# Whole attention: three PSUM banks in rotation for the scores and three for the maxima

## What was changed

The four score banks, two a head, become three that the fills of both heads take in turn. The two banks of the maxima, one a head, become three taken in turn. Bank numbers run through the four steps of a body (`bank`); 32 fills a step and 128 a body are no multiple of three, so `since` gives how many fills back the same bank was last filled (3, except for the first three fills of a body). The two pairs of semaphores of the scores, one a head, become one pair that counts both heads' fills in order. The order of instructions on every engine stays.

```diff
@@ -938,6 +938,7 @@
     MAXES = KT * GROUPS_Q * HEADS_PER_STEP
     PARTS = 8
     TURN_FIRST, TURN_SECOND = 11, 3
+    RING = 3
     CLEAR = EXPERTS * STRIDE // STEPS
     assert PAIRS == 1 << 3 and F % 2 == 0
     with ExitStack() as ctx:
@@ -958,8 +959,7 @@
         maxT = [sb(f"maxT{g}", [P, QC, HEADS_PER_STEP, HD], BF16) for g in range(GROUPS_Q)]
         weighed, sums, out = ([sb(f"{n}{i}", [P, BANK]) for i in range(2)] for n in ("weighed", "sums", "out"))
         zeros = sb("zeros", [P, D])
-        psS = [[ctx.enter_context(nc.psum_tensor(f"d_psS{a}{i}", [P, BANK], F32)) for i in range(2)] for a in range(2)]
-        psM = [ctx.enter_context(nc.psum_tensor(f"d_psM{i}", [P, BANK], F32)) for i in range(2)]
+        psS, psM = ([ctx.enter_context(nc.psum_tensor(f"d_ps{n}{i}", [P, BANK], F32)) for i in range(RING)] for n in "SM")
         psO = ctx.enter_context(nc.psum_tensor("d_psO", [P, BANK], F32))
         psT = ctx.enter_context(nc.psum_tensor("d_psT", [ROWS, TOK], BF16))
 
@@ -967,7 +967,7 @@
         loaded = [sem(f"loaded{s}") for s in range(SLOTS)]
         max_full, max_taken, raw_step, max_ready = sem("max_full"), sem("max_taken"), sem("raw_step"), sem("max_ready")
         max_turned, max_placed = sem("max_turned"), sem("max_placed")
-        s_full, exp_done = ([sem(f"{n}{a}") for a in range(2)] for n in ("s_full", "exp_done"))
+        s_full, exp_done = sem("s_full"), sem("exp_done")
         av_done, o_full, o_taken = sem("av_done"), sem("o_full"), sem("o_taken")
         inv_ready, o_ready = sem("inv_ready"), sem("o_ready")
         stored, cleared, carried = [sem(f"stored{i}") for i in range(2)], sem("cleared"), sem("carried")
@@ -978,6 +978,18 @@
             return slice(at, at + HD)
 
         CONSTS = GROUPS_Q + 4
+        PER_STEP = 2 * F
+        assert PER_STEP == MAXES
+        LONGEST = 5
+
+        def bank(p, n):
+
+            return (p * PER_STEP + n) % RING
+
+        def since(p, n):
+
+            local, around = p * PER_STEP + n, SLOTS * PER_STEP
+            return RING if local >= RING else next(d for d in range(1, LONGEST + 1) if (around + local - d) % around % RING == local % RING)
 
         with nc.Block() as block:
             @block.sync
@@ -1030,8 +1042,8 @@
                     f, a = divmod(n, HEADS_PER_STEP)
                     c, h = divmod(f, 2)
                     r = rows(p, a)
-                    pe.wait_ge(max_taken, s * MAXES + n + 1)
-                    pe.matmul(psM[a][:], Q[p // 2][r, c * P:(c + 1) * P], K[p // 2][r, h * BANK:(h + 1) * BANK],
+                    pe.wait_ge(max_taken, s * MAXES + n + 1 + LONGEST - since(p, n))
+                    pe.matmul(psM[bank(p, n)][:], Q[p // 2][r, c * P:(c + 1) * P], K[p // 2][r, h * BANK:(h + 1) * BANK],
                               start=True, stop=True, tile_position=(r.start, 0)).then_inc(max_full, 1)
 
                 def turn(s, g):
@@ -1046,23 +1058,22 @@
 
                 def minus_max(s, p, i, a):
 
-                    g, r = i // KT, rows(p, a)
-                    pe.wait_ge(exp_done[a], s * F + i + 1)
-                    pe.matmul(psS[a][i % 2][:], ones_b[r, :], maxQ[p // 2][r, g * BANK:(g + 1) * BANK],
+                    g, r, n = i // KT, rows(p, a), 2 * i + a
+                    pe.wait_ge(exp_done, s * PER_STEP + n + 1 + LONGEST - since(p, n))
+                    pe.matmul(psS[bank(p, n)][:], ones_b[r, :], maxQ[p // 2][r, g * BANK:(g + 1) * BANK],
                               start=True, stop=False, tile_position=(r.start, 0))
 
                 def scores(p, i, a):
 
                     g, kt = divmod(i, KT)
                     r = rows(p, a)
-                    pe.matmul(psS[a][i % 2][:], K[p // 2][r, kt * P:(kt + 1) * P], Q[p // 2][r, g * BANK:(g + 1) * BANK],
-                              start=False, stop=True, tile_position=(r.start, 0)).then_inc(s_full[a], 1)
+                    pe.matmul(psS[bank(p, 2 * i + a)][:], K[p // 2][r, kt * P:(kt + 1) * P], Q[p // 2][r, g * BANK:(g + 1) * BANK],
+                              start=False, stop=True, tile_position=(r.start, 0)).then_inc(s_full, 1)
 
                 def weigh(s, p, i):
 
                     g, kt = divmod(i, KT)
-                    for a in range(2):
-                        pe.wait_ge(exp_done[a], s * F + i + 3)
+                    pe.wait_ge(exp_done, s * PER_STEP + 2 * i + 2 + LONGEST)
                     if kt == 0:
                         pe.wait_ge(o_taken, s * GROUPS_Q + g + 1)
                     for at in range(4):
@@ -1146,9 +1157,10 @@
                 def step(s, p, nxt):
                     for i in range(F):
                         for a in range(2):
-                            act.wait_ge(s_full[a], s * F + i + 1)
+                            n = 2 * i + a
+                            act.wait_ge(s_full, s * PER_STEP + n + 1)
                             used(s, i, a)
-                            act.activation(probs[a][i % 2][:], psS[a][i % 2][:], ACT.Exp).then_inc(exp_done[a], 1)
+                            act.activation(probs[a][i % 2][:], psS[bank(p, n)][:], ACT.Exp).then_inc(exp_done, 1)
                         if i == KT:
                             take(s, p, 0)
                         if i == TURN_SECOND:
@@ -1159,8 +1171,7 @@
 
                 act.sem_inc(max_placed, 1)
                 act.sem_inc(o_taken, 1)
-                for a in range(2):
-                    act.sem_inc(exp_done[a], 2)
+                act.sem_inc(exp_done, LONGEST)
                 place(0, 0, 0)
                 with act.Fori(0, BODIES - 1) as it:
                     each_step(it, False, step)
@@ -1195,20 +1206,20 @@
                 dve.memset(sums[1][:], 1.0).then_inc(consts_set, 1)
                 dve.memset(zeros[:], 0.0).then_inc(consts_set, 1)
                 dve.wait_ge(consts_set, CONSTS)
-                dve.sem_inc(max_taken, 2)
-
-                def reduce(s, n):
+                dve.sem_inc(max_taken, LONGEST)
+
+                def reduce(s, p, n):
 
                     f, a = divmod(n, HEADS_PER_STEP)
                     c, h = divmod(f, 2)
                     g, c = divmod(c, QC)
                     dve.wait_ge(max_full, s * MAXES + n + 1)
-                    dve.tensor_reduce(raw[:, g, a, c, h:h + 1], psM[a][:], AX.X, ALU.max).then_inc(max_taken, 1)
+                    dve.tensor_reduce(raw[:, g, a, c, h:h + 1], psM[bank(p, n)][:], AX.X, ALU.max).then_inc(max_taken, 1)
 
                 def split(s, g):
 
                     base = 2 * (s * GROUPS_Q + g)
-                    dve.wait_ge(max_taken, s * MAXES + (g + 1) * (MAXES // 2) + 2)
+                    dve.wait_ge(max_taken, s * MAXES + (g + 1) * (MAXES // 2) + LONGEST)
                     dve.tensor_reduce(negmax[g][:], raw[:, g], AX.X, ALU.max, negate=True).then_inc(raw_step, 1)
                     dve.wait_ge(raw_step, base + 1)
                     dve.wait_ge(max_turned, s * GROUPS_Q + g + 1)
@@ -1229,15 +1240,15 @@
                 def step(s, p, nxt):
                     for i in range(F):
                         if nxt is not None:
-                            reduce(s + 1, 2 * i)
-                            reduce(s + 1, 2 * i + 1)
+                            reduce(s + 1, nxt, 2 * i)
+                            reduce(s + 1, nxt, 2 * i + 1)
                             if i % KT == KT - 1:
                                 split(s + 1, i // KT)
                         if 1 <= i <= PARTS:
                             invert(s - 1, (p - 1) % SLOTS, i - 1)
 
                 for n in range(MAXES):
-                    reduce(0, n)
+                    reduce(0, 0, n)
                     if n % (MAXES // 2) == MAXES // 2 - 1:
                         split(0, n // (MAXES // 2))
                 with dve.Fori(0, BODIES - 1) as it:
```

## What the kernel has to compute

```python
dots = jnp.einsum('bhqd,bhkd->bhqk', q, k) * SCALE
attn = jax.nn.softmax(dots, axis=-1)
out = jnp.einsum('bhqk,bhkd->bhqd', attn, v)
```

## Where the time went without the edit

| | |
|---|---|
| time, median of 3 | 3920.44 us (3915.73 to 3924.2) |
| the profiled execution | 3916.87 us, span 3915.1 us |
| mean granted TensorE clock | 0.934 of full speed |
| whole attention, first fill to the last | 1509.8 to 2145.6 us |
| TensorE busy in 1570 to 1650 us | 78.68 of 80.00 us, clock 1.00 |
| VectorE busy there | 52.79 of 80.00 us |
| ScalarE busy there | 42.92 of 80.00 us |
| clock in 1530 to 1570 us | 0.57 |
| reduction of a bank (`raw<-psM`) | 512 times, 686 ns |
| exponential (`p<-psS`) | 512 times, 595 ns |

### Its profile

The page is one execution under the profiler, slowest core; times in us unless marked ns, Lnnn a source line. Parts: engine busy times, 40 slices in busy tenths (PEclk is TensorE's granted clock), DMA queues, the critical chain, the costliest instruction groups (busy, mean ns, idle before and its releaser), DMA issues. The chain is left out here.

```text
span 3915.1 us, 48881 instructions
## 1 busy us (share of the span) xinstructions
PE 3467.5 (89%) x17344; PEld 1602.1 (41%) x17345; DVE 1159.6 (30%) x2148; ACT 954.5 (24%) x1970; POOL 403.1 (10%) x417
## 2 busy tenths in 40 slices
PE   6893999799999998999999799996899989999990
PEld 3452777544444443323233254442344434333440
DVE  4544666403021213666566230000000000000004
ACT  2221555311010200555555211110111111111110
POOL 1100111102020100000000013430000000000007
PEclk8996889899999996999999889997999999999995
DMA  4329877411010102121211501104746473767528
GB/s 138 116 91 213 179 166 167 151 42 70 0 70 11 38 16 59 32 68 50 73 50 58 196 1 61 50 23 179 293 158 230 155 294 126 264 242 268 204 91 257
DMA packets 239490, 484.62 MB, mean 124 GB/s; under 512 B 63543, under 2 KB 64359, under 8 KB 239308
## 3 DMA queue, kind: packets, MB, share of 16 engines
q1 hardware_dynamic: 226028, 452.11, 35.6%
q0 software_dynamic: 10240, 26.67, 2.1%
q10 hardware_dynamic: 3040, 3.44, 0.3%
HBM read 369.16 MB, written 122.92 MB: 126 GB/s over the span
## 5 line engine op out<-in xcount | busy, mean ns | idle before, releaser
L1206 DVE TENSOR_REDUCE d_raw<-d_psM 128x1 f32<-128x512 f32 x512 | 329.9, 686 | 238.5 <-PE d_psM L1034 238.5
L1034 PE MATMUL d_psM<-d_k,d_q 32*128 32x512 f32 x1024 | 367.3, 682 | 22.2 <-DMA d_v<-v 12.0
L1151 ACT ACTIVATE d_p<-d_psS 128x512 f32<-128x512 f32 x512 | 277.8, 595 | 250.6 <-PE d_psS L1058 249.5
L2308 DVE TENSOR_TENSOR g_h<-g_silu,g_psU 128x512 f32<-128x512 f32 x92 | 63.2, 687 | 749.5 <-PE g_psU L2149 439.4
L1071 PE MATMUL d_psO<-d_p,d_v 128*32 128x512 f32 x1024 | 271.8, 608 | 3.4 <-ACT d_p L1151 0.3
L1071 PE MATMUL d_psO<-d_p,d_ones 128*32 128x512 f32 x1024 | 271.7, 610 | 0.0
L1058 PE MATMUL d_psS<-d_q,d_k 32*128 32x512 f32 x1024 | 267.9, 601 | 0.0
L1596 PE MATMUL c_psM<-c_xnT,c_w 128*128 128x512 f32 x512 | 223.1, 598 | 3.7 <-ACT c_xnT L1446 3.7
L1605 PE MATMUL c_psA<-c_w,c_hT 128*128 128x512 f32 x512 | 220.4, 592 | 0.0
L2149 PE MATMUL g_psG<-g_wg,g_xT 128*128 128x512 f32 x480 | 219.3, 600 | 0.0
L2198 PE MATMUL g_psD<-g_wd,g_hT 128*128 128x512 f32 x480 | 217.5, 596 | 0.0
(11 more groups left out here) (246 smaller groups left out, 5239.4 us busy)
## 6 DMA issues: line engine op xcount, KB each, us to landing
g_wg<-L_ffn_wg SPq DMA_DIRECT2D x32, 2048.0 KB, 8.2
g_wu<-L_ffn_wu SPq DMA_DIRECT2D x32, 2048.0 KB, 11.8
g_wd<-L_ffn_wd SPq DMA_DIRECT2D x32, 2048.0 KB, 13.6
xbuf<-d_zeros SPq DMA_DIRECT2D x16, 1280.0 KB, 7.0
g_x<-xbuf SPq DMA_DIRECT2D x33, 512.0 KB, 10.2
out_e<-g_y SPq DMA_DIRECT2D x32, 512.0 KB, 10.0
b_kA<-k SPq DMA_DIRECT2D x64, 220.5 KB
k<-a_pieces SPq DMA_DIRECT2D x8, 1323.0 KB, 4.8
```

Of the source, the lines that this page charges most:

```text
L1034: pe.matmul(psM[a][:], Q[p // 2][r, c * P:(c + 1) * P], K[p // 2][r, h * BANK:(h + 1) * BANK], start=True, stop=True, tile_position=(r.sta ...
L1151: act.activation(probs[a][i % 2][:], psS[a][i % 2][:], ACT.Exp).then_inc(exp_done[a], 1)
L1206: dve.tensor_reduce(raw[:, g, a, c, h:h + 1], psM[a][:], AX.X, ALU.max).then_inc(max_taken, 1)
```

## On the chip

Faster: a run takes 0.75% less time than it did.

| | before | after |
|---|---|---|
| time, median of 4 | 3922.32 us (3915.73 to 3925.34) | 3892.03 us (3887.32 to 3896.76) |
| profiled execution | 3916.87 us, span 3915.1 us | 3891.23 us, span 3889.4 us |
| first fill of the maxima | 1509.78 us | 1507.63 us |
| first scores | 1556.33 us | 1541.03 us |
| last copy of `psO` starts | 2184.9 us | 2153.5 us |

The ratio is 0.9925, interval 0.9907 to 0.9943: faster by 30 us, between 22 and 36 us. The stage holds all of it: from the first fill to the last copy it took 2184.9 - 1509.78 = 675.1 us before and 2153.5 - 1507.63 = 645.9 us after, 29.2 us less. Outside the stage the two profiled executions differ by 3.5 us the other way (their spans by 25.7 us); no edit touches that part.

What follows compares the result with a forecast made beforehand. TensorE was taken to set the pace in whole attention, alternating between scores and weighing V. From 3920 us, minus 21 (rounds), 14 (prologue) and 2 (loop boundaries), came 3883 us, range 3868 to 3903.

Steps and rivals of the forecast that it cites:

- The prologue: First step's 32 fills, run alone at low clock: 0.95 us a fill instead of 1.43, gaining 14 us.
- The rounds: Whole attention's long rounds: 2.39 us falls to 2.17, 0.22 us in 6.5 of 16 rounds, 15 steps, gaining 21 us.
- The body starts: Cold rounds at the three loop boundaries, at low clock, wait for VectorE too: some 2 us gained.
- the two terms: Gains of the rounds, 21 us over 15 steps, and of the cold rounds at three loop boundaries, some 2 us.
- the scores' ring: Four score banks become three: second head's first matmul waits for the previous round's first exponential, fitting by 0.13 us.
- The feared side: Exponential's signal 0.3 us late in each of 256 rounds: 77 us added, kernel near 3960 us; chance of slower 0.06.

Runs made afterwards that it cites:

- the scores' ring alone: Kernel after the change, but the maxima keep one bank a head; scores take three banks in turn: 3925.95 us, ratio 1.0035 to the kernel before.
- the early load: Kernel after the change, plus a one-column exponential at each ScalarE loop body's start, before it waits for scores: 3886.83 us, ratio 0.9921 to the kernel before.

## Review

### Why the prediction was right in its sum and wrong in one place

The forecast was 3883 us, 37 us less than before; measured was 3892 us, 30 us less. The prologue and the rounds, which make 35 of the 37 us, came about nearly as forecast wherever no loop body starts; what was lost is at those starts and in the last step.

**The main cause.** The kernel became faster because a fill for the maxima waits for VectorE's reduction three back instead of two back. In the traces the whole-attention stage shrank from 675.1 to 645.9 us. With that wait set back to two in the steps alone, the three banks kept, steps 0 to 14 took 594.0 us instead of 575.3; with it set back in the prologue alone, the prologue took 46.5 us instead of 33.4 and the kernel lost 12 us by its ratio, 10 us by its median. The scores' three banks with the old banks for the maxima made no gain: 3925.95 us, against 3917.91 us for the kernel before, timed in the same round.

**The prologue, forecast 14 us: right.** It was priced as three fills in flight over a latency of 2.85 us, so 0.95 us a fill. Measured were three reductions in 2.85 us, and 46.55 us became 33.40: 13.2 us. The clock, which might have risen, stayed at 0.50 of full speed. The Trainium skill (Perfetto Trace Analysis, under Matmuls) says that independent groups of matmuls should rotate through different PSUM banks so that the evacuation of one overlaps the matmuls of the next. The prologue agrees, and shows that two banks did not suffice where a fill takes 2.1 us to finish and a reduction 0.65 us to clear it.

**The rounds, forecast 0.22 us in 6.5 of 16 rounds in 15 steps, 21 us: right in each step inside a body.** Such a step went from 38.47 to 37.05 us, 1.42 us, where 6.5 x 0.22 is 1.43. The two agree so closely by some luck. Five rounds, of 2.38 or 2.72 us, lost 0.20 to 0.21 us each and the second round 0.30 us; the last 0.09 us came at the step's end, and came there too with the scores' ring alone, so the maxima's third bank is worth 1.33 us a step. The usual rounds now take 2.17 us, those with a turn of the maxima 2.52. The twelve steps of 0 to 14 that do not open a body gained 17.2 us together.

**The body starts, forecast a gain of 2 us over the rounds' own: wrong, and the step that failed.** The reasoning was that the rounds at the low clock there wait for VectorE too, and that three banks for the scores cost nothing, since the exponential ends 1.90 us after its round began, the next round begins at 2.17, and 0.13 us are left to spare. That margin was worked out for a usual round at full clock, with V weighed between two rounds of scores. In the second round of a step nothing is weighed yet, so it begins 1.1 us after the first when nothing waits. At a body start the first exponential had still to come then, behind a table load of 1.28 us, and the second head's first matmul waits for it: in the kernel after, 1.65 us of idle at the start of body 2 and again of body 3, which the kernel with four banks did not have.

The three first steps of a body took 124.35 us before and 124.96 us after, so they gained nothing, where the two terms together had given them 3 x 1.4 + 2 = 6 us. With three score banks (and their merged semaphores) but only two banks for the maxima they took 128.47 us, and with three banks each but the fills' wait in the steps set back to two 127.96 us. So the scores' ring costs about 4 us there, a price that the forecast put at nothing, and the longer wait of the maxima brought 3.0 to 3.5 us, where 6 were forecast. With the table load pulled ahead of the scores in the changed kernel they took 119.81 us, so 5.2 us hung on that load. The kernel before has the load too, and was not run with it moved; how much of the 5.2 us is the ring's doing is not shown. A single start tells less than the three together, as the clock falls and returns at other moments in each trace: with the wait in the prologue alone set back, which leaves these steps' code as it is, bodies 2 and 3 opened with 40.69 and 41.86 us instead of 42.29 and 40.69, and the three sum to 124.86 us.

The Trainium skill (ScalarE: Activation LUTs, What ACT_TABLE_LOAD costs) gives 1283 ns for the load and 1380 ns more for a drain at every switch to a different set. The trace agrees with the first (1.28 us). No such drain shows behind the load, as the exponential began 0.01 us after its end; ahead of it ScalarE had been idle for 4.20 us, in which one could not be seen.

**The last step.** It makes no fills, so it had nothing to gain, and its second round waits for the first exponential with nothing to hide the wait: from its second round's start to its third's 3.07 us instead of 2.41, and 37.2 instead of 36.6 us from its first scores to the last copy of the weighed sums. In the steps inside a body the same wait is there and costs nothing by itself: with the scores' ring alone that round stayed at 3.47 us.

**The feared side.** A late signal of the exponential in each of 256 rounds, 77 us, did not occur: the warm rounds stayed at 2.17 us, and with the scores' ring alone a step inside a body took 38.38 us against 38.47.

The sum in the traces: 13.2 (prologue) + 17.2 (twelve steps) - 0.6 (three first steps) - 0.6 (last step) = 29.2 us, which is the stage's 29.2, beside the medians' 30.3.

### What to carry to other kernels

Where banks are scarce, give them to the consumer that the producer waits for: one bank moved from the scores, which had time to spare in its usual rounds, to the maxima brought 30 us of 3922 us. Price a ring at the starts of its loop bodies as well as in its steady rounds: with fewer banks the first rounds can wait for an engine that is still loading a table. A one-column exponential ahead of the loop body's work took that load off the path, 5.2 us in the trace, though the times alone (ratios 0.9921 and 0.9925) don't tell the two kernels apart. And look for alternating periods: an engine that reads 98% busy can still hold a stall in every other round.

### What the runs showed of the hardware

The lost 0.22 us of every other round did not show as idle time. TensorE read 78.68 of 80.00 us busy before, since the records of the scores' matmuls (0.59 us from 1731.17 on) lie over the gap ahead of the late fill at 1731.28; only the starts of rounds, 2.39 and 2.17 us apart, gave it away. With the steps' wait set back to two, the late fill came 0.32 us behind the round's other one again, and its row names no releaser either.

How long the clock stays low at a body start differs from start to start. At the start of body 2 the granted clock was back at its upper level (2.4 GHz, the lower being 1.2) about 8 us after the first scores before the change, and about 11 us after it, where TensorE had idled another 1.65 us in the second round. With the table load moved ahead it was back within 7 us. That looks as if a pause were paid twice, but at the start of body 3 it was not: with the same 1.65 us of idle the clock was back after 7.4 us, against 8.3 before the change. So it is not shown that the further idle time prolongs the low clock. The windows of 4 us from the first scores on: body 2 after, body 2 with the early load, body 3 after:

```profile
1697.30:1701.30 4.00, 2.65 (x11) 0.87 (x11) 1.29 (x2) 1.64 (x2) 0.00 (x0) 0.55 0.03 8
1701.30:1705.30 4.00, 3.70 (x17) 0.94 (x17) 1.52 (x3) 1.81 (x4) 0.00 (x0) 0.50 0.00 0
1705.30:1709.30 4.00, 4.00 (x28) 1.26 (x28) 1.71 (x4) 1.08 (x2) 0.00 (x0) 0.67 0.00 0
```

```profile
1692.90:1696.90 4.00, 3.62 (x16) 1.69 (x20) 1.29 (x2) 2.57 (x4) 0.00 (x0) 0.50 0.03 8
1696.90:1700.90 4.00, 4.00 (x26) 0.62 (x18) 1.75 (x3) 1.09 (x2) 0.00 (x0) 0.67 0.00 0
1700.90:1704.90 4.00, 4.00 (x40) 1.31 (x40) 3.42 (x6) 2.38 (x5) 0.00 (x0) 1.00 0.01 2
```

```profile
1854.20:1858.20 4.00, 2.50 (x11) 0.73 (x11) 1.29 (x2) 1.79 (x3) 0.00 (x0) 0.57 0.02 6
1858.20:1862.20 4.00, 3.86 (x21) 1.10 (x25) 1.67 (x3) 1.66 (x4) 0.00 (x0) 0.58 0.00 0
1862.20:1866.20 4.00, 4.00 (x36) 1.00 (x34) 2.64 (x6) 1.71 (x4) 0.00 (x0) 1.00 0.00 0
```

The number behind the five pairs of busy time and counts is the granted clock: in the third window 0.67 in the first table, 1.00 in the other two. The fall came behind the idle time and not with it, again at differing moments: before the change the first scores' matmuls after 2.92 us of idle still took 0.61 us, and those of the next round 1.22; after it, behind 3.05 us of idle, those of the first round already took 1.11.

Two variants with a wait of two back in the steps spread more widely than the others, up to 3938 and 3955 us in executions with a mean clock of 0.923 to 0.927. Why is open. The wait alone does not do it, as the kernel before has it too and stayed within 3909 to 3926 us in 20 executions.
